# Token routing in two orders of two batches, with the first order's expert tiles placed beside the last batch's router

### Which function is being tuned?

```python
h = conv_embedding(x)                                  # 3 taps: sum of three gathered table rows
n = layernorm(h)
q, k, v, t = split(n @ W_qkv)                          # 8 heads of 64
out1 = softmax(q @ k.T / 8) @ v
out2 = decay(|i - j|) @ t                              # fixed weights exp(-|i-j|/e), rows sum to 1
h = h + concat(out1, out2) @ W_out + b_out
n = layernorm(h)
p = softmax(n @ Ws + bs); e = argmax(p)                # one of 8 experts for each token
h = h + (gelu(n @ W1[e] + b1[e]) @ W2[e] + b2[e]) * max(p)
```

### What does the change do?

The tokens are put into two orders: batches 0 and 1, and batches 2 and 3, each with its own DRAM tensor, its own counts, padding rows and tile table, and ranks that start anew at batch 2. Each order has 23 tiles, so 46 expert tiles run instead of 39, with all of their steps written out in the timetable in place of a loop. The separate router stage is gone: the last batch's out-projection and router are entries of the same timetable, at numbers between 4.6 and 22.5 behind the end of attention, where one number is now one expert tile. The tile tables are computed by GpSimd (26 small dependent operations for each order) instead of VectorE; the first table and the scatter of batch 2 stand in the last head pair. The expert weights are loaded during attention, into space that the gathered embedding rows had; the ring of copied tile weights has 3 places instead of 4.

```diff
-SLOT_TILES = (BATCH * SEQ + EXPERTS * (P - 1)) // P
 TOKENS = BATCH * SEQ
+SPLIT = BATCH // 2
+SORTS = (SPLIT * SEQ, (BATCH - SPLIT) * SEQ)
+SORT_TILES = [(tokens + EXPERTS * (P - 1)) // P for tokens in SORTS]
+SLOT_TILES = sum(SORT_TILES)
...
+X_RING, W_RING = 8, 3
+TAIL = STEPS * NPAIR + 1
+ROUTER = (dict(stats=(13.4, 19.4), var=23.4, root=25.61, scale=26.61, xn=29.45, rt=(38.9, 39.6), lg=47.6, choose=(51.55, 53.4, 59.4),
+               rk=61.6, place=(61.45, 63.55), scatter=64.75),
+          dict(stats=(11.4, 19.4), var=23.4, root=24.9, scale=25.1, xn=27.45, rt=(30.9, 38.9), lg=39.6, choose=(43.4, 45.4, 47.4),
+               rk=47.6, place=(51.6, 53.4), scatter=54.75),
+          dict(stats=(6.5, 10.3), var=10.9, root=12.0, scale=12.1, xn=12.7, rt=(14.3, 15.2), lg=16.5, choose=(17.2, 17.3, 17.4),
+               rk=18.7, place=(19.4, 19.9), scatter=21.0))
...
+        when = ROUTER[min(max(b - (BATCH - 3), 0), 2)]
+        for half in range(2):
+            dve.append((after + when["stats"][half], ("rstats", b, half)))
+            pe.append((after + when["rt"][half], ("rt", b, half)))
+            act.append((after + when["rt"][half] + 0.3, ("rt", b, half)))
+        dve.append((after + when["var"], ("rvar", b)))
+        act.append((after + when["var"] + 0.41, ("rsqrt", b)))
+        dve.append((after + when["root"], ("rroot", b)))
+        (pool if b < LAST else dve).append((after + when["scale"], ("rscale", b)))
+        for t in range(TPB):
+            if b < LAST:
+                act.append((after + when["xn"] + t // 2 * 2 + 0.01 * t, ("rxn", b, t)))
+            else:
+                (act if t < QUAD else dve).append((after + when["xn"] + 0.3 * (t % QUAD), ("rxn", b, t)))
+        pe.append((after + when["lg"], ("lg", b)))
+        dve.append((after + when["lg"] + (0.3 if b < LAST else 0.6), ("lg", b)))
+        for i in range(3):
+            dve.append((after + when["choose"][i], ("choose", b, i)))
+        act.append((after + when["choose"][0] + 0.9, ("rex", b)))
+        pe.append((after + when["rk"], ("rk", b)))
+        dve.append((after + when["rk"] + (0.3 if b < LAST else 0.6), ("rk", b)))
+        for i in range(2):
+            dve.append((after + when["place"][i], ("place", b, i)))
+        for i in range(QUAD):
+            pool.append((after + when["scatter"] + (1.5 if b < LAST else 0.5) * i, ("scatter", b, i)))
+    for n, (x, y) in enumerate(((STAGE * LAST + 54.9, 1), (TAIL + 18.5, 0.5))):
+        pe.append((x, ("cn", n)))
+        dve.append((x + 0.6, ("cn", n)))
+        pool.append((x + 1.0, ("sort", n)))
+        pool.append((x + 1.0 + 2 * y, ("table", n)))
+        sp.append((x + 1.7 + y, ("pads", n)))
+    for e, u in enumerate((9, 10, 11, 12, 13, 5, 6, 7)):
+        sp.append((STEPS * u + 9.0, ("w", e)))
+    for t in range(SLOT_TILES):
+        x = TAIL + t
+        sp.append((TAIL - 6 + 0.2 * t if t < X_RING else max(x - X_RING + 1.0, TAIL + 23 if t >= SORT_TILES[0] else 0), ("load", t)))
+        pe.append((x - 2, ("turn", t)))
+        act.append((x - 2 + 0.3, ("turn", t)))
+        dve.append((x - 2 + 0.1, ("pick", t)))
+        pe.append((x - 1 + 0.01, ("hid", t)))
+        act.append((x - 1 + 0.5, ("hid", t)))
+        pe.append((x + 0.02, ("y", t)))
+        dve.append((x + 0.6, ("y", t)))
+        pool.append((x - 1 + 0.7, ("ids", t)))
+        pool.append((x + 0.9, ("give", t)))
...
-    xd = nc.dram_tensor("sorted_rows", [(EXPERTS + 1) * REGION, ROW], F32, kind="Internal").ap()
+    xd = [nc.dram_tensor(f"sorted_rows{n}", [(EXPERTS + 1) * REGION, ROW], F32, kind="Internal").ap() for n in range(2)]
...
+def tiles_of_experts(nc, link, c):
+    link(nc.gpsimd.tensor_scalar(c.nt[:], c.cnt[:], 1.0 / P, (P - 1) / P - 0.5 + 0.5 / P, ALU.mult, ALU.add))
+    link(nc.gpsimd.tensor_scalar(c.nt[:], c.nt[:], 2.0 ** 23, None, ALU.add))
+    link(nc.gpsimd.tensor_scalar(c.nt[:], c.nt[:], -2.0 ** 23, None, ALU.add))
+    link(nc.gpsimd.tensor_copy(c.be[0][:, EXPERTS:], c.nt[:]))
+    for k in range(3):
+        a, d = c.be[k], c.be[k + 1]
+        link(nc.gpsimd.tensor_tensor(d[:, EXPERTS:], a[:, EXPERTS:], a[:, EXPERTS - 2 ** k:2 * EXPERTS - 2 ** k], ALU.add))
+    link(nc.gpsimd.tensor_tensor(c.base[:], c.be[3][:, EXPERTS:], c.nt[:], ALU.subtract))
+def table_of_tiles(nc, link, c, n, tables_done):
+    tiles = SORT_TILES[n]
+    at = slice(sum(SORT_TILES[:n]), sum(SORT_TILES[:n]) + tiles)
+    tile = c.small[:, SM_TILE:SM_TILE + tiles]
+    cmp, fold, low = c.cmp[:, 0:tiles, :], c.fold[:, 0:tiles, :], c.low[:, 0:tiles]
+    def folded(src):
+        link(nc.gpsimd.tensor_tensor(fold, src[:, :, 0:4], src[:, :, 4:8], ALU.add))
+        link(nc.gpsimd.tensor_tensor(fold[:, :, 0:2], fold[:, :, 0:2], fold[:, :, 2:4], ALU.add))
+        link(nc.gpsimd.tensor_tensor(c.row[:, 0:tiles], fold[:, :, 0], fold[:, :, 1], ALU.add))
+    link(nc.gpsimd.tensor_tensor(cmp, over_e(tile, tiles), over_t(c.base[:], tiles), ALU.subtract))
+    link(nc.gpsimd.tensor_scalar(cmp, cmp, 0.0, None, ALU.is_ge))
+    folded(cmp)
+    link(nc.gpsimd.tensor_scalar(c.row[:, 0:tiles], c.row[:, 0:tiles], -1.0, None, ALU.add))
+    link(nc.gpsimd.tensor_copy(c.te[:, at], c.row[:, 0:tiles]))
+    link(nc.gpsimd.tensor_scalar(low, c.row[:, 0:tiles], float(-REGION), None, ALU.mult))
+    link(nc.gpsimd.tensor_tensor(low, low, c.small[:, SM_ROW:SM_ROW + tiles], ALU.add))
+    link(nc.gpsimd.tensor_tensor(cmp, cmp, over_t(c.be[0][:, EXPERTS - 1:2 * EXPERTS - 1], tiles), ALU.mult))
+    folded(cmp)
+    link(nc.gpsimd.tensor_scalar(c.row[:, 0:tiles], c.row[:, 0:tiles], float(-P), None, ALU.mult))
+    link(nc.gpsimd.tensor_tensor(low, low, c.row[:, 0:tiles], ALU.add))
+    link(nc.gpsimd.tensor_scalar(c.row[:, 0:tiles], tile, c.be[3][:, 2 * EXPERTS - 1:2 * EXPERTS], None, ALU.is_lt))
+    link(nc.gpsimd.tensor_tensor(low, c.row[:, 0:tiles], low, ALU.mult))
+    nc.gpsimd.tensor_copy(c.first_row[:, at], low).then_inc(tables_done, 1)
...
+                    if kind == "load":
+                        n, r = sort_of(u), u % X_RING
+                        if u in (0, SORT_TILES[0]):
+                            sp.wait_ge(tables_done, n + 1)
+                            sp.wait_ge(pad_out, 16 * (2 + EXPERTS * (n + 1)))
+                            sp.wait_ge(scattered[n], 16 * TPB * (BATCH - SPLIT if n else SPLIT))
+                        if u < X_RING:
+                            sp.wait_ge(misc_full, MISC_FULL["v", NPAIR - 1, 1])
+                            sp.wait_ge(xs_done, BATCH)
+                        else:
+                            sp.wait_ge(y_ready, u + 1 - X_RING)
+                            sp.wait_ge(id_done, u + 1 - X_RING)
+                        row = sp.value_load(c.first_row[0:1, u:u + 1], min_val=0, max_val=EXPERTS * REGION + TOKENS)
+                        sp.dma_start(xs_t[r], xd[n][bass.ds(row, P), :]).then_inc(x_in[r], 16)
...
+                    elif kind == "sort":
+                        pool.wait_ge(zeroed, 5)
+                        pool.wait_ge(later_in, 16 * LATER)
+                        pool.wait_ge(cn_done, e[1] + 1)
+                        tiles_of_experts(nc, link, c)
+                    elif kind == "table":
+                        table_of_tiles(nc, link, c, e[1], tables_done)
+                    elif kind == "ids":
+                        t = e[1]
+                        r = t % X_RING
+                        pool.wait_ge(x_in[r], 16 * (t // X_RING + 1))
+                        if t >= X_RING:
+                            pool.wait_ge(y_out[r], 16 * (t // X_RING))
+                        nc.gpsimd.tensor_tensor(rid[r][:], xs_t[r][:, ROW_ID:ROW_ID + 1].bitcast(I32), none[:], ALU.add).then_inc(id_done, 1)
+                    elif kind == "give":
+                        t = e[1]
+                        r = t % X_RING
+                        pool.wait_ge(id_done, t + 1)
+                        pool.wait_ge(y_ready, t + 1)
+                        nc.gpsimd.indirect_dma_start(out.rearrange("b t d -> (b t) d"), bass.IndirectOffsetOnAxis(rid[r][:].bitcast(U32), 0),
+                                                     ro_t[r], None, bounds_check=last_token, oob_is_err=False).then_inc(y_out[r], 16)
...
+                    elif kind == "pick":
+                        n = sort_of(u)
+                        if u == 0:
+                            dve.wait_ge(ew_in, 16 * EXPERTS)
+                            dve.wait_ge(s_full, STEPS * (NPAIR - 1))
+                        if u in (0, SORT_TILES[0]):
+                            dve.wait_ge(tables_done, n + 1)
+                        if u >= W_RING:
+                            dve.wait_ge(y_sum, u + 1 - W_RING)
+                        expert = dve.value_load(c.te[0:1, u:u + 1], min_val=0, max_val=EXPERTS - 1)
+                        nc.vector.tensor_copy(w_t[u % W_RING], ew[:, bass.ds(expert, 1), :].rearrange("p a b -> p (a b)")).then_inc(w_ready, 1)
```

(108 more changed lines are left out.)

471 lines of the change are left out of this document (112 added, 359 removed).

### Where does the old version spend its time?

One profiled execution on the slowest core, in us unless ns is written; L12 is line 12 of the kernel. 1 busy time (PEld: TensorE's weight loads), 2 busy tenths in 40 slices (PEclk: granted clock), 3 DMA queues, 4 the chain that ended last, 5 costly groups with the idle time before them and its releaser, 6 DMA issues. The chain is left out here.

```text
span 935.2 us, 16758 instructions
## 1 busy us (share of the span) xinstructions
PE 839.3 (90%) x6064; PEld 497.8 (53%) x6064; DVE 577.1 (62%) x819; ACT 449.5 (48%) x713; POOL 682.1 (73%) x441
## 2 busy tenths in 40 slices
PE   0589999999999999899999998999999999419996
PEld 0245554545564545455645454556554645319996
DVE  1566668666557786666666866565578651244664
ACT  0344555544446565353456653444475443205663
POOL 4628889878877997688968865887687778234775
PEclk9879999999999999999999998999999999658998
DMA  5200111100001111002001000010000001453331
GB/s 171 73 1 2 30 29 46 29 14 12 13 13 30 34 32 28 13 12 59 13 2 24 12 14 1 13 59 12 13 13 14 20 15 30 164 193 91 90 88 33
DMA packets 57852, 36.45 MB, mean 39 GB/s; under 512 B 41260, under 2 KB 48808, under 8 KB 57777
## 3 DMA queue, kind: packets, MB, share of 16 engines
q1 hardware_dynamic: 52944, 22.83, 10.1%
q0 software_dynamic: 4832, 12.63, 4.2%
HBM read 27.00 MB, written 8.10 MB: 38 GB/s over the span
## 5 line engine op out<-in xcount | busy, mean ns | idle before, releaser
L614 POOL TENSOR_TENSOR psum_keys<-psum_keys,probs 128x1024 f32<-128x1024 f32 x192 | 462.0, 2406 | 131.6 <-ACT probs L639 114.7
L717 DVE TENSOR_REDUCE mx<-max_scores 128x2 f32<-128x1024 f32 x252 | 308.2, 1223 | 199.6 <-PE max_scores L886 198.6
L639 ACT ACTIVATE probs<-scores 128x1024 f32<-128x1024 f32 x256 | 249.5, 1025 | 219.5 <-PE scores L869 219.4
L899 PE MATMUL values<-probs,v 128*64 128x512 f32 x1024 | 242.5, 594 | 0.0
L899 PEld LDWEIGHTS values<-probs,v 128*64 128x64 f32 x1024 | 70.0, 137 | 114.4 <-issue 106.0
L886 PE MATMUL max_scores<-k_hi,q_hi 64*128 64x512 f32 x504 | 118.7, 463 | 11.3 <-DVE mx L717 9.9
L886 PEld LDWEIGHTS max_scores<-k_hi,q_hi 64*128 64x128 f32 x504 | 51.0, 196 | 118.9 <-issue 81.6
L869 PE MATMUL scores<-max_rows,ones_rows 64*128 64x512 f32 x512 | 104.2, 396 | 0.0
L867 PE MATMUL scores<-q_hi,k_lo 64*128 64x512 f32 x512 | 103.7, 395 | 0.0
L865 PE MATMUL scores<-q_lo,k_hi 64*128 64x512 f32 x512 | 103.6, 395 | 0.0
L863 PE MATMUL scores<-q_hi,k_hi 64*128 64x512 f32 x512 | 103.4, 396 | 0.0
(11 more groups left out here) (169 smaller groups left out, 908.4 us busy)
## 6 DMA issues: line engine op xcount, KB each, us to landing
den<-den_inverse_rows SPq DMA_DIRECT2D x64, 128.0 KB, 2.9
xs<-sorted_rows SPq DMA_DIRECT2D x39, 129.0 KB, 2.1
expert_weights<-experts SPq DMA_DIRECT2D x8, 578.0 KB, 7.7
max_rows<-neg_max SPq DMA_DIRECT2D x128, 1.0 KB
sorted_rows<-pad_row_s SPq DMA_DIRECT2D x9, 129.0 KB, 2.3
den_by_query<-den SPq DMA_DIRECT2D x64, 2.0 KB
den_inverse_rows<-den_by_query SPq DMA_DIRECT2D x64, 2.0 KB, 2.0
out<-row_out,row_id POOLq DMA_INDIRECT x39, 2.6
```

The lines of the kernel that those rows point to most:

```text
L614: nc.gpsimd.tensor_tensor(ps[half][:], ps[half][:], pr[:, g % RING, :], ALU.add).then_inc(key_sums, 1)
L639: nc.scalar.activation(pr[:, g % RING, :], s_ps[g % 2][:], ACT.Exp, scale=SCALE).then_inc(exp_done, 1)
L717: nc.vector.tensor_reduce(mx2[:, t, :, kt], max_tile(STEPS * u + 2 * t + kt), AX.X, ALU.max).then_inc(red_done, 1)
L899: last = nc.tensor.matmul(o_ps[r, :], vb[p][:, kt, r], pr[:, g % RING, cols(a)], start=(kt == 0), stop=(kt == TPB - 1))
```

### How long did it take before?

| what | us |
|---|---|
| median of 3 runs (lowest, highest) | 939.71 (937.12, 942.66) |
| the profiled execution: its time, its span | 936.92, 935.2 |
| TensorE busy over the span | 839.3 (90%) |
| GpSimd, VectorE, ScalarE busy | 682.1, 577.1, 449.5 |
| TensorE busy in 820 to 830, in 830 to 840 | 1.56, 0.00 (granted clock 0.50) |
| TensorE busy in 840 to 850 | 8.10 (clock 0.50) |
| TensorE busy in 870 to 880 | 9.85 (clock 1.00) |
| VectorE, ScalarE, GpSimd busy in 870 to 880 | 6.52, 6.45, 7.04 |
| out-projection of the last batch on TensorE, half 0, half 1 | 3.71, 5.83 |
| logits of the last batch on TensorE (at clock 0.50) | 3.58 |

### Faster or slower?

Slower: a run takes 1.8% more time than it did.

The changed kernel takes 957.15 us (median of 4 runs, 954.89 to 958.57) against 939.73 us (now the median of 4 runs); the ratio is 1.0182, with a 95% interval of 1.0144 to 1.0221. It is 17 us slower. The span of the profiled execution went from 935.2 to 953.1 us.

What follows compares the result with a forecast made beforehand. The second order's chain was taken to set the end: slots at about 840, first transpose at about 868, plus 62 us gives a span of 930, against the median about 934, put a little lower at 930 us, range 914 to 946.

Steps and rivals of the forecast that it cites:

- What bounds the tail: After attention: TensorE paces expert tiles at 2.05 us each, 94.3 us for 46; the second order's chain sets the end.
- When the tail begins: End of attention's last products, taken as 788.1 us; 20 tiles plus 11 us then put the second order's slots at about 840.
- The way from the last slots to the second order: GpSimd's table 9 us, scatters 10.1, row writes 5, then landing and load 5: first transpose at about 868.
- The rest: From the second order's first transpose to the end: 94.6 us less 32.8 for 16 fewer tiles, so 61.8 us.
- The way to slower: VectorE and GpSimd stretch the first 20 tiles by 8 us, GpSimd work delays attention by 5: 947 us; slower 0.25.

### Why was the prediction wrong?

The prediction was 930 us with a range of 914 to 946, and a chance of 0.58 for faster by over 0.5%. The kernel took 957.15 us, 1.8% more than before.

- **What bounds the tail.** The tail is what follows attention: the last batch's router and the expert tiles. It was said that TensorE sets the pace of the tiles, 2.05 us each, that the first order's 23 tiles fill the time in which TensorE waited, and that the second order's chain sets the end. That holds: four tiles took 7.98 us, and the second order's first transpose came after TensorE had waited 26.7 us for a load.
- **When the tail begins: the step that failed.** The sum began the tail at 788.1 us, where attention's last products ended before, and so put the last slots at 840 and the first order's last tile at 846. The last products ended at 804.9, the slots came at 857.8, 18 us late, and TensorE was through with the first order at 861.4. From the last products to the slots 52 us were predicted and 52.9 measured, so the 18 us are nearly all in where the tail begins, a term that the sum took over unchanged from the kernel before. Nothing else in the sum is off by as much.
- **Why it began late.** In the last head pair GpSimd, which also adds up the exponentials, got eight scatters and 26 table operations. The exponentials, 8.0 us ahead of the kernel before at the ninth of the last head pair's 16 steps (761.1 against 769.1), ended 5.1 us behind it, the last one after a wait of 6.2 us for GpSimd; GpSimd's sums of them ended at 801.7 instead of 789.0. Behind the last exponential the last products came 15.2 us later where they had come 3.5 us later: TensorE's order has the first tile in front of them, that tile's weights stand behind a reciprocal on VectorE, and this waited for denominators that SyncE sent at 790.4, 15.3 us after they were copied. With the first order's table alone moved earlier the kernel took 948.62 us, with batch 2's scatters alone moved behind attention 951.59 us. The two together gave no more, 950.39 us, as SyncE's queue then decided: GpSimd's sums ended at 780.8, but padding rows and tile loads kept the denominators back for 14 us, and attention's last products ended at 794.2.
- **The way from the last slots to the second order.** Predicted 28 us (840 to 868), measured 30.3. The reason given, GpSimd's queue of table, scatters and row writes, is right: with the second order's table of tiles computed on VectorE instead of GpSimd the way was 22.7 us and the kernel took 950.21 us. The 26 table operations took about 10.2 us with their gaps, not 9, as each was priced like one of 128x8 values.
- **The rest.** From that transpose to the end 61.8 us were predicted from 16 tiles fewer, and 65.0 measured; what the 3 us are stays open. The end as predicted was thus 868 + 62 and came as 888.1 + 65.0. The 7 tiles that the two orders add cost 14.7 us, near the 14.4 that 2.05 us each make: with them left out the kernel took 942.48 us.
- **The way to slower.** The prediction named a way to slower, in which the first 20 tiles are stretched by 8 us and the work put on GpSimd in the last head pair holds attention up by 5, for 947 us. Only the second half of it is what happened: no stretch shows between the last products and the slots (52.9 us for 52). The held attention was the right mechanism at too small a size: the last products came 16.8 us later, as GpSimd's work holds more than its own length once three other in-order queues have work behind it.

The main cause of the loss is the work added to the in-order queues of GpSimd and SyncE, in the last head pair, where it made attention's last products end at 804.9 us instead of 788.1, and in front of the second order. With that work moved (the first order's table and padding rows earlier, batch 2's scatters behind attention, the second order's table on VectorE), and all 46 tiles and both orders kept, the kernel took 930.92 us, a ratio of 0.9912 to the kernel before where the change has 1.0182. In that form the change is a gain of 0.9% (0.6 to 1.2%). What keeps it so small is that 7 tiles are added and that the last batch's chain passes between tiles: from the last exponential to the last slots it still takes 65.0 us in that kernel, against 39.6 before. How much of the gain is due to the padding rows was not run by itself. Between the kernel with the first table and the scatters moved (950.39 us) and the one with everything moved, the last products came 7.2 us earlier in the traces, which is an estimate of their share. That 930.92 us is near the 930 predicted is luck: the second table on VectorE saves 7.5 us that the prediction did not have, and the way from the last products to the slots takes 4.7 us more than it allowed for (56.7 against 52).

The Trainium skill, page "PSUM — Partial Sum Buffer", section "Engine vs sequencer instructions", says that the queues of ScalarE, VectorE and GpSimd are strict FIFO. The trace agrees: the reciprocal on VectorE that turns the denominators over began after 28.0 us of idle time ended by a DMA, and the first tile's weight copy, which stands behind it in VectorE's order, began only 0.9 us after it.

### What carries over to other kernels?

Before work is moved into a gap of one engine, ask of every in-order queue that must prepare it what already stands there and what will stand behind it: here 26 small operations and eight scatters of an engine that was 73% busy held three others. Put preparation as early as its data allow: here the first table went nearly 23 steps earlier, and the kernel was 8.5 us faster for it. Loads that wait for it might also stand behind the short transfers of the running chain; no run here tried that. And when one fix and two fixes give the same time, look in the trace for the queue that took over before calling the second fix useless.

### What did the runs show of the hardware?

A copy of one tile's weights on VectorE takes 0.76 us, but 2.45 us at 794.2 while GpSimd was adding 128x1024 tiles. The Trainium skill, page "SBUF — State Buffer", section "SBUF: two separate sides", says that VectorE and GpSimd share one pair of ports as an exclusive lock: where a VectorE instruction needs that pair, whichever of the two starts first holds it for its whole instruction, and the other waits. The trace agrees: one sum on GpSimd took 2.4 us, and this copy lost 1.7 us. In the kernel of 930.92 us two such copies at 779.6 took 3.72 us together beside the same kind of sums, and one at 776.8 only 0.83 us, so not every copy loses.

TensorE's granted clock in the changed kernel was 1.00 (2.4 GHz) from 782 to 784 and 0.50 (1.2 GHz) from 786 on, after TensorE had been idle for 2.6 us in front of the first tile's transpose. It stayed at 0.50 until 802, over a further 6.1 us of idle time, and was 1.00 again from 804. The eight matmuls of a tile's first layer took 2.05 us there and 1.06 us later. In the hole of 26.7 us it was 0.50 again (870 to 880), and the first such group behind it took 1.92 us.
